# Cross-attention and a mixture layer on eight cores: the bias product moved behind the query transposes, GpSimd's first rounding behind the query remainders, idle products of TensorE paced by waits

## The chip, the cores and the metric

One Trainium2 chip, two dies of four NeuronCores. The kernel runs on all eight cores; each takes two of the sixteen batch rows, and the weights are repeated on every core. The cores exchange nothing. The time is device microseconds (us) of the slowest core, which is a little more than that core's span in the trace, since the span runs from its first to its last instruction only. Engines: TensorE (PE in the trace; PEld is its weight load), VectorE (DVE), ScalarE (ACT), GpSimd (POOL) and SyncE (SP), whose queue issues every transfer.

## The reference

For each of a core's two batch rows n (128 tokens of 256 features, and a context of 128 rows of 64 features):

```python
x = x + attention(layernorm(x), ctx, ctx) @ Wc.T + bc    # 16 query heads of 16, 4 key groups
t = layernorm(x)
probs = softmax(t @ w_router)                            # 128 experts, the best four kept
mix = p / sum(p), p = amplitude0**2 + amplitude1**2      # each expert weighs 8 bases
basis = silu(t @ w_gate) * (t @ w_up)                    # 8 bases of 128
out = x + (sum of weighted bases) @ w_down \
        + (silu(t @ shared_gate) * (t @ shared_up)) @ shared_down
```

The context serves as keys and as values; there is no projection of queries. Products whose error matters are computed in three parts: an operand is rounded to a short form ("hi"), the remainder is kept ("lo"), and hi x hi, hi x lo and lo x hi are summed.

## The kernel before, in words

Each engine has its own program, written out by hand as a list of calls; there is no scheduler. The order of the calls is the order on the engine, and semaphores are all that ties the engines together. Two batch rows, n = 0 and 1, run interleaved.

**The start.** SyncE issues x of row 0, the context, x of row 1, the bias, the projection `Wc`, then the weights of 512 KB each, all on one queue. VectorE clears tiles and computes the mean and the variance of row 0, and GpSimd, which has first copied the context into `v_ones` (`copy_values`, L336), turns the variance into 1/deviation (`rsqrt`, L326, tile `rstd`).

**Queries.** The normalised row goes into `q_parts` as rounded values (`q_hi`, L991), as remainders (`q_lo`, L998, VectorE, both inputs in SBUF) and as the rounded values once more (`q_again`, ScalarE for row 0, GpSimd L341 for row 1). TensorE transposes these (`transpose_q`, L667, four products for each half h of the heads), ScalarE or VectorE copy the result out (`qT`). Keys take the same way: `transpose_k` (L655), tile `kT`.

**Row maxima.** `max_scores(n, v)` (L680, two products for each of four units v) gives the scores, and `maxima` (VectorE, L1029, 0.65 us each in a series) reduces them into `q_parts`, so that `transpose_q_max` (L694) carries the negated maximum into the second round of products: `scores` (L709), `exps` (ScalarE, L487, tile `probs`), `values` (L728), `transpose_values` (L736), `reciprocal` and `divide` (VectorE, L1034 and L1039), `transpose_attn` (L742), `project` (L753), the residual `y` (L1061). ScalarE's list in this stretch begins with `evacuate_q_max(0, 0)` (L481) and ends with `exps(1, 3)` (L487).

**The bias.** `broadcast_bias` (TensorE, L637) multiplies a column of ones by the bias row into `ps_w`, a bank that the projection's transposes use later; `mean_of_bias` (ScalarE, L506) takes its mean, `add_bias` (VectorE, L1004, two instructions) adds it to the centred rows (`xcb`, read first by `add_projection`, L1061). `transpose_projection` (L646) waits for both `add_bias`, as it overwrites the bank.

**The mixture.** `transpose_y` (L761), `route` (L771), and 66 products of w_hi, w_lo (L789), with `tanh`, `gate`, `basis` between. The roundings `weight_hi` are made by GpSimd for two pieces (L346, 128x1024 each) and by ScalarE for three (L519), the remainders `weight_lo` by GpSimd (L352). `choose` (VectorE, L1110) gives the chosen experts, `transpose_chosen` (L778) needs them; `mix_powers` (VectorE, L1189) gives the experts' weights of the bases.

**Idle products.** `keep_warm(count, bank)` (L632) issues products of ones whose result nobody reads. Before the change there are 18 at the start of TensorE's program, ahead of the wait for the first transpose.

Of the kernel before, what the change touches and what calls it, by code (L numbers as in the profile page):

```python
# [44 lines left out]
def build(nc, x, ctx_in, wc, bc, w_router, w_gate, w_up, w_down, amplitudes, expert_scale,  # L45
# [20 lines left out]
    with ExitStack() as stack:  # L66
# [109 lines left out]
        ps_w = bank[7]  # L176
        ps_pv = [bank[1], bank[7]]
# [56 lines left out]
        def piece(t, i):  # L234
            return t[:, :, PIECES[i]:PIECES[i] + W]
# [80 lines left out]
        def _(pool):  # L316
# [80 lines left out]
            copy_values(0)  # L397
# [13 lines left out]
            weight_lo(2, 1)  # L411
            weight_lo(4, 0)
            weight_lo(4, 1)
            weight_lo(1, 0)
            rsqrt2(0)
            weight_lo(3, 0)
            split_down_lo()
            weight_lo(1, 1)
            rsqrt2(1)
            weight_lo(3, 1)  # L420
            split_shared_lo(0)
            sum_to_four(0)
            sum_to_two(0)
            sum_to_one(0)
            sum_first_half(1)
# [4 lines left out]
        def _(act):  # L430
# [72 lines left out]
            def mean_of_bias():  # L503

                act.wait_ge(bias_ps, 1)
                nc.scalar.activation(bias_share[:, :], ps_w[:, 0:D], ACT.Copy, scale=1.0 / D,  # L506
# [65 lines left out]
            evacuate_kT(0)  # L572
            evacuate_qT(0, 1)
            evacuate_kT(1)
            normalize_second()
            mean_of_bias()
# [3 lines left out]
            exps(0, 0)  # L580
            exps(0, 1)
            evacuate_q_max(0, 1)
            evacuate_wcT()
            evacuate_values(0, 0)
            exps(0, 2)
            exps(0, 3)
            split_router_hi()
            evacuate_q_max(1, 0)
            evacuate_values(0, 1)
            evacuate_q_max(1, 1)  # L590
            evacuate_attnT(0, 0)
            exps(1, 0)
            evacuate_attnT(0, 1)
            exps(1, 1)
            exps(1, 2)
# [3 lines left out]
            square_amplitudes()  # L599
            weight_hi(4)  # L600
            evacuate_values(1, 1)
            weight_hi(1)
            evacuate_attnT(1, 0)
            evacuate_attnT(1, 1)
            split_down_hi()
            copy_logits(0)
            weight_hi(3)
            tanh_shared(0)
            y_hi(1)
            tanh(0, 1)  # L610
            copy_logits(1)
            exp_logits(0)
            tanh(0, 0)
            copy_chosenT(0)
            evacuate_sT(0)
            tanh_shared(1)
            split_shared_hi(0)
# [707 lines left out]
```

## Time and profile before

| | |
|---|---|
| three runs | 52.48, 52.60 and 53.31 us, median 52.60 |
| profiled execution | 52.61 us, span 50.8 us on core 1, the slowest |
| spans of the eight cores | 47.2 to 50.8 us |
| busy share of the span on core 1 | PE 89%, DVE 66%, POOL 56%, ACT 55% |
| chain that ended last | PE 63%, DVE 12%, ACT 6%, DMA 6% |

The views are all of the same execution. "Granted clock" is the share of full speed that TensorE's clock was allowed. A row of the timeline merges instructions of one line that follow each other closely; `x2` is their count. Products of full fp32 operands are recorded as two entries each.

### The profile page before, as it was taken

To read this page: it belongs to the slowest core of one execution; us is meant where nothing else is said; L and a number is where in the kernel's file an instruction comes from. 1 tells how busy PE (TensorE), PEld (TensorE's weight loads), DVE (VectorE), ACT (ScalarE), POOL (GpSimd) and SP (SyncE) were. 2 spreads that over 40 slices of the span, in tenths; PEclk is the share of its full clock that TensorE was granted. 3 is DMA by queue.
4 is the path that set the end of the run, shared out by engine and by line. 5 is a ranking of instruction groups with operands and counts; after the bars stand their busy time and mean duration, and the time that the engine had idled before them with its cause. 6 is when DMAs were issued, how large, how long until landed. Compare 5 with 4: busy or idle time off the path is not lost.

```text
span 50.8 us, 960 instructions; the slowest of 8 cores (47.2 to 50.8 us)
## 1 busy us (share of the span) xinstructions
PE 45.0 (89%) x267; PEld 35.0 (69%) x267; DVE 33.7 (66%) x122; ACT 28.1 (55%) x66; POOL 28.4 (56%) x38
## 2 busy tenths in 40 slices
PE   3997499999899998899899999997999999999700
PEld 3662488759699593774296887883887788999400
DVE  2972768889987797304354089799889987880520
ACT  4803760774395999696995775564672641502000
POOL 3103604369999975900059999998640088880000
PEclk9999999999999999999999999999999999999999
DMA  0425899999988300000000000000000000000032
GB/s 0 131 68 179 100 163 190 339 393 408 364 243 260 111 6 13 0 0 0 6 0 0 0 0 0 0 0 0 0 0 0 0 13 0 0 0 0 0 120 86
DMA packets 3734, 4.06 MB, mean 80 GB/s; under 512 B 785, under 2 KB 2706, under 8 KB 3730
## 3 DMA queue, kind: packets, MB, share of 16 engines
q1 hardware_dynamic: 3730, 4.01, 26.9%
q8 instruction: 2, 0.03, 0.3%
q14 instruction: 2, 0.02, 0.1%
HBM read 3.75 MB, written 0.26 MB: 79 GB/s over the span
## 4 chain that ended last, share of the span: by engine, by line
PE 63%; DVE 12%; ACT 6%; DMA 6%; issue 4%; POOL 2%; SPq 1%; ACTq 0%; POOLq 0%
PE bank L789 23%; PE bank L680 7%; DMA ctx_sb<-in_ctx 6%; PE bank L667 5%; ACT probs L487 4%; PE bank L709 3%; PE bank L870 3%; DVE q_parts L1029 3%; PE bank L694 2%; PE bank L728 2%; PE bank L637 2%; PE bank L858 2%; PE bank L753 2%; PE bank L875 2%; PE bank L771 2%
## 5 line engine op out<-in xcount | busy, mean ns | idle before, releaser
L352 POOL TENSOR_TENSOR w_lo<-w_all,w_hi 128x512 fp32r<-128x512 f32 x10 | 12.7, 1286 | 4.4 <-ACT w_hi L519 4.4
L789 PE MATMUL bank<-w_hi,yT_hi 128*128 128x512 f32 (+1 forms) x22 | 9.4, 428 | 0.0
L789 PE MATMUL bank<-w_hi,yT_lo 128*128 128x512 f32 (+1 forms) x22 | 8.2, 374 | 0.0
L789 PE MATMUL bank<-w_lo,yT_hi 128*128 128x512 f32 (+1 forms) x22 | 8.2, 374 | 0.0
L1029 DVE TENSOR_REDUCE q_parts<-bank 128x4 fp32r<-128x512 f32 x8 | 5.2, 686 | 0.9 <-PE bank L680 0.7
L487 ACT ACTIVATE probs<-bank 128x512 f32<-128x512 f32 x8 | 4.7, 599 | 1.2 <-PE bank L709 1.1
L680 PE MATMUL bank<-kT,qT 128*128 128x256 f32 x16 | 4.8, 407 | 0.1
L1147 DVE SCALAR_TENSOR_TENSOR bases<-bank,coeff,gated 128x128 f32<-128x128 f32 x16 | 4.5, 343 | 0.4 <-PE bank L789 0.4
L789 PEld LDWEIGHTS bank<-w_hi,yT_lo 128*128 128x128 f32 x22 | 4.1, 188 | 0.8
L632 PE MATMUL bank<-const-bfloat16-1.0 128*128 128x256 bf16 x18 | 4.0, 414 | 0.8 <-PEq L1312 0.8
L789 PEld LDWEIGHTS bank<-w_hi,yT_hi 128*128 128x128 f32 x22 | 4.2, 189 | 0.7 <-DVE bases L1147 0.2
L789 PEld LDWEIGHTS bank<-w_lo,yT_hi 128*128 128x128 f32 x22 | 4.2, 190 | 0.4
L709 PE MATMUL bank<-q_maxT,kT 128*128 128x256 f32 x16 | 4.1, 354 | 0.0
L680 PEld LDWEIGHTS bank<-kT,qT 128*128 128x128 f32 x16 | 3.4, 272 | 0.9 <-issue 0.9
L547 ACT ACTIVATE tanh_g<-bank,rstd 128x512 f32<-128x512 f32 x4 | 2.7, 686 | 2.1 <-PE bank L789 2.1
L346 POOL TENSOR_TENSOR w_hi<-w_all,const-float32-1.0 128x1024 fp32r<-128x1024 f32 x2 | 3.8, 1938 | 0.0
L632 PEld LDWEIGHTS bank<-const-bfloat16-1.0 128*128 128x128 bf16 x18 | 2.5, 142 | 1.8 <-issue 0.7
L476 ACT ACTIVATE qT<-bank 128x512 fp32r<-128x512 f32 x3 | 1.8, 598 | 2.9 <-PE bank L667 2.9
L709 PEld LDWEIGHTS bank<-q_maxT,kT 128*128 128x128 f32 x16 | 2.8, 222 | 0.8 <-issue 0.6
L519 ACT ACTIVATE w_hi<-w_all 128x1024 fp32r<-128x1024 f32 x3 | 3.2, 1069 | 0.0
L481 ACT ACTIVATE q_maxT<-bank 128x512 fp32r<-128x512 f32 x4 | 2.4, 596 | 1.2 <-PE bank L694 1.2
L998 DVE TENSOR_TENSOR q_parts<-normed,q_parts 128x128 fp32r<-128x128 f32 x4 | 2.9, 739 | 0.2 <-ACT normed L467 0.2
(133 smaller groups left out, 102.3 us busy)
## 6 DMA issues: line engine op xcount, KB each, us to landing
w_all<-in_L_ffn_w_gate SPq DMA_DIRECT2D x2, 512.0 KB, 7.6
w_all<-in_L_ffn_w_up SPq DMA_DIRECT2D x2, 512.0 KB, 8.9
rows<-in_x SPq DMA_DIRECT2D x2, 128.0 KB, 3.1
wc_sb<-in_L_xattn_Wc SPq DMA_DIRECT2D x1, 256.0 KB, 4.6
w_all<-in_L_ffn_shared_w_gate SPq DMA_DIRECT2D x1, 256.0 KB, 7.7
w_all<-in_L_ffn_shared_w_up SPq DMA_DIRECT2D x1, 256.0 KB, 8.7
down_sb<-in_L_ffn_shared_w_down SPq DMA_DIRECT2D x1, 256.0 KB, 7.4
out<-out_sb SPq DMA_DIRECT2D x2, 128.0 KB, 1.8
```

Of the source, the lines that this page charges most:

```text
L346: nc.gpsimd.tensor_tensor(piece(w_hi, i), piece(w_all, i), nc.const_aps.tensor(1.0, [P, KC, W], F32), ALU.mult).then_inc(w_hi_done[i], 1)
L352: nc.gpsimd.tensor_tensor(piece(w_lo, i)[:, c, :], piece(w_all, i)[:, c, :], f32(piece(w_hi, i)[:, c, :]), ALU.subtract).then_inc(w_lo_don ...
L487: nc.scalar.activation(probs[n][v][:, :, :].rearrange("t x s -> t (x s)"), ps_score[v % 2][:, :], ACT.Exp, scale=SCORE_SCALE).then_inc(pro ...
L519: nc.scalar.activation(piece(w_hi, i), piece(w_all, i), ACT.Copy).then_inc(w_hi_done[i], 1)
L547: nc.scalar.activation(tanh_g[half][n][:, :], ffn_bank(n, "gate", half)[:, :], ACT.Tanh, scale=rstd2[n][:, 1:2]).then_inc(tanh_done[half][ ...
L632: nc.tensor.matmul(dst[:, 0:W // 2], ones[:, 0:P], ones[:, 0:W // 2], start=True, stop=True)
L680: t = nc.tensor.matmul(ps_max[p][:, 2 * T * j:2 * T * (j + 1)], qT[n][:, h, 2 * p + j, :], kT[:, n, h, :, :].rearrange("r a t -> r (a t)") ...
L709: t = nc.tensor.matmul(ps_score[p][:, 2 * S * a:2 * S * (a + 1)], kT[:, n, h, a, :], q_maxT[n][:, h, 2 * p:2 * p + 2, :].rearrange("r j s ...
L789: t = nc.tensor.matmul(ffn_bank(n, what, half)[:, 0:width], l[n][:, c, :], r[:, c, col:col + width], start=(c == 0 and i == 0), stop=(c == ...
L998: nc.vector.tensor_tensor(q_place(n, h, 1), half_of(normed[n], h), f32(q_place(n, h, 0)), ALU.subtract).then_inc(q_lo_done[n], 2)
L1029: nc.vector.tensor_reduce(places[:, p, :, :, 3 * DH], ps_max[p][:, :].rearrange("s (j a t) -> s j a t", a=2, t=T), AX.X, ALU.max).then_inc ...
L1147: nc.vector.scalar_tensor_tensor(out=bases[n][:, k, :], in0=src, scalar=coeff[n][:, k:k + 1], in1=gated[half][n][:, i * I:(i + 1) * I], op ...
```

## The change

The edit does four things.

1. The bias product gets a bank of its own (`ps_bias`, bank 2) and moves from behind `max_scores(0, 1)` to behind `max_scores(1, 0)`, with a wait for the last query transpose's copy. `mean_of_bias` and `add_bias` move back with it, and `transpose_projection`, no longer bound to them, moves ahead of `max_scores(0, 2)`.
2. GpSimd's `weight_hi` waits for all four increments of `q_lo_done[1]`, that is for both `q_lo` of row 1. `copy_values(0)` moves behind the first `weight_hi`, and `copy_values(1)` takes its place at the start; the pieces' order changes.
3. The idle products: 17 at the start, 3 more behind a wait for `rstd` of row 0, and five pairs between the transposes and score products; 30 in all for 18.
4. All lists are reordered, the mixture's part too.

```diff
+        ps_bias = bank[2]
...
             def weight_hi(i):
                 pool.wait_ge(w_loaded[i], 16)
+                pool.wait_ge(q_lo_done[1], 4)
...
-            copy_values(0)
+            copy_values(1)
             rsqrt(0)
...
             weight_hi(0)
-            weight_hi(2)
-            copy_values(1)
-            weight_lo(2, 0)
+            copy_values(0)
             weight_lo(0, 0)
             weight_lo(0, 1)
+            weight_hi(2)
+            weight_lo(2, 0)
...
                 pe.wait_ge(bias_loaded, 16)
-                nc.tensor.matmul(ps_w[:, 0:D], nc.const_aps.tensor(1.0, [1, P], F32), bias_row[:, :], start=True, stop=True
+                pe.wait_ge(qT_done[1][1], 2)
+                nc.tensor.matmul(ps_bias[:, 0:D], nc.const_aps.tensor(1.0, [1, P], F32), bias_row[:, :], start=True, stop=True
...
             def transpose_projection():
                 pe.wait_ge(wc_loaded, 16)
-                pe.wait_ge(bias_mean_done, 1)
-                pe.wait_ge(xcb_done, 2)
+                pe.wait_ge(ident_made, 1)
...
-            keep_warm(18, bank[3])
+            keep_warm(17, bank[5])
+            pe.wait_ge(rstd_done, 1)
+            keep_warm(3, bank[5])
             pe.wait_ge(const_made, 1)
             transpose_k(0)
+            keep_warm(2, bank[5])
             transpose_q(0, 0)
             transpose_k(1)
+            keep_warm(2, bank[5])
             max_scores(0, 0)
             transpose_q(0, 1)
             max_scores(0, 1)
-            broadcast_bias()
+            transpose_projection()
+            keep_warm(2, bank[5])
             max_scores(0, 2)
+            keep_warm(2, bank[5])
             transpose_q_max(0, 0)
+            max_scores(0, 3)
             transpose_q(1, 0)
-            max_scores(0, 3)
+            keep_warm(2, bank[5])
             transpose_q(1, 1)
...
```

**VectorE, first half of the attention stage.** Before (q_parts and xc are the queries and the centred row, qT the transposed queries, wc_sum a sum of the projection):

```order
L1021 CAST qT<-bank 128x256
L976 BN_AGGR moments<-stats 128x2
L1021 CAST qT<-bank 128x256
L980 TENSOR_SCALAR var_eps<-moments 128x1
L984 TENSOR_SCALAR xc<-rows,moments 128x256
...
L998 TENSOR_TENSOR q_parts<-normed,q_parts 128x2x4x16 x2
L1004 SCALAR_TENSOR_TENSOR xcb<-bank,bias_mean,xc 128x256 x2
L1029 TENSOR_REDUCE q_parts<-bank 128x4 x2
L1010 TENSOR_REDUCE wc_sum<-bank 128x2
```

and now:

```order
L1030 CAST qT<-bank 128x256
L993 TENSOR_SCALAR xc<-rows,moments 128x256
L989 TENSOR_SCALAR var_eps<-moments 128x1
L1030 CAST qT<-bank 128x256
...
L1007 TENSOR_TENSOR q_parts<-normed,q_parts 128x2x4x16 x2
L1038 TENSOR_REDUCE q_parts<-bank 128x4 x2
L1019 TENSOR_REDUCE wc_sum<-bank 128x2
```

The two additions of the bias have left the place between the remainders and the maxima, and the centring and the variance of row 1 stand between the two copies of qT.

**GpSimd, from the queries of row 1 on.** Before:

```order
L341 TENSOR_TENSOR q_parts<-q_parts,const-float32-1.0 128x2x4x16 x2
L346 TENSOR_TENSOR w_hi<-w_all,const-float32-1.0 128x2x512 x2
L336 COPY v_ones<-ctx_sb 128x4x16
L352 TENSOR_TENSOR w_lo<-w_all,w_hi 128x512 x3
L358 TENSOR_TENSOR router_lo<-router_sb,router_hi 128x256
```

and now:

```order
L342 TENSOR_TENSOR q_parts<-q_parts,const-float32-1.0 128x2x4x16 x2
L348 TENSOR_TENSOR w_hi<-w_all,const-float32-1.0 128x2x512
L337 COPY v_ones<-ctx_sb 128x4x16
L354 TENSOR_TENSOR w_lo<-w_all,w_hi 128x512 x2
L348 TENSOR_TENSOR w_hi<-w_all,const-float32-1.0 128x2x512
L354 TENSOR_TENSOR w_lo<-w_all,w_hi 128x512
L360 TENSOR_TENSOR router_lo<-router_sb,router_hi 128x256
```

The copy of the context that stands here is now that of row 0, behind one rounding; before it was that of row 1, behind two.

**TensorE, from the idle products to the queries' maxima.** Before:

```order
L632 MATMUL bank<-const-bfloat16-1.0 128x256 x18
L655 MATMUL bank<-ident_r,k_parts 128x128 x4
L667 MATMUL bank<-ident_r,q_parts 128x128 x4
L655 MATMUL bank<-ident_r,k_parts 128x128 x4
L680 MATMUL bank<-kT,qT 128x256 x2
L667 MATMUL bank<-ident_r,q_parts 128x128 x4
L680 MATMUL bank<-kT,qT 128x256 x2
L637 MATMUL bank<-bias_row,const-float32-1.0 128x256
L680 MATMUL bank<-kT,qT 128x256 x2
L694 MATMUL bank<-ident_r,q_parts 128x128 x4
```

and now:

```order
L634 MATMUL bank<-const-bfloat16-1.0 128x256 x20
L657 MATMUL bank<-ident_r,k_parts 128x128 x4
L634 MATMUL bank<-const-bfloat16-1.0 128x256 x2
L669 MATMUL bank<-ident_r,q_parts 128x128 x4
L657 MATMUL bank<-ident_r,k_parts 128x128 x4
L634 MATMUL bank<-const-bfloat16-1.0 128x256 x2
L682 MATMUL bank<-kT,qT 128x256 x2
...
L648 MATMUL bank<-ident_f,wc_sb 128x128 x4
L634 MATMUL bank<-const-bfloat16-1.0 128x256 x2
L682 MATMUL bank<-kT,qT 128x256 x2
L634 MATMUL bank<-const-bfloat16-1.0 128x256 x2
L696 MATMUL bank<-ident_r,q_parts 128x128 x4
```

The bias product is gone from here, the four transposes of the projection have come, and four of the five pairs of idle products stand in this piece.

## Rows read from the trace of the kernel before

**Rows 1.** Spans and granted clock of all cores.

```profile
core 0: 48.9 us, clock 0.964
core 1: 50.8 us, clock 0.999
...
core 3: 47.2 us, clock 1.000
```

**Rows 2.** Timeline, core 1: start us, us, engine, line, operation [idle before <-releaser].

```profile
4.80 0.56 POOL L326 TENSOR_TENSOR rstd<-var_eps,neg_half 128x1 f32<-128x1 f32 x1
...
10.79 2.29 DVE L998 TENSOR_TENSOR q_parts<-normed,q_parts 128x128 fp32r<-128x128 f32 x2 [0.23 <-ACT normed L467]
11.00 3.84 POOL L346 TENSOR_TENSOR w_hi<-w_all,const-float32-1.0 128x1024 fp32r<-128x1024 f32 x2
13.01 0.86 DVE L1004 SCALAR_TENSOR_TENSOR xcb<-bank,bias_mean,xc 128x256 f32<-128x256 f32 x2
```

**Rows 3.** Timeline, core 3, the same lines.

```profile
4.47 0.56 POOL L326 TENSOR_TENSOR rstd<-var_eps,neg_half 128x1 f32<-128x1 f32 x1
...
9.78 0.54 DVE L998 TENSOR_TENSOR q_parts<-normed,q_parts 128x128 fp32r<-128x128 f32 x2 [0.28 <-ACT normed L467]
...
10.82 3.75 POOL L346 TENSOR_TENSOR w_hi<-w_all,const-float32-1.0 128x1024 fp32r<-128x1024 f32 x2 [0.84 <-DMA w_all<-in_L_ffn_w_gate]
```

**Rows 4.** Line L998 on core 1: duration ns min/median/max.

```profile
L998 DVE TENSOR_TENSOR q_parts<-normed,q_parts x4: 292/344/1977, 5.9 to 11.1; 128x128 fp32r<-128x128 f32 x4
```

**Rows 5.** Timeline, core 1, TensorE.

```profile
0.78 4.00 PE L632 MATMUL bank<-const-bfloat16-1.0 128*128 128x256 bf16 x18 [0.78 <-PEq L1312]
...
5.79 0.72 PE L655 MATMUL bank<-ident_r,k_parts 128*128 128x128 f32 x4 [1.02 <-POOL k_parts L330]
...
9.57 1.22 PE L637 MATMUL bank<-bias_row,const-float32-1.0 1*128 1x256 f32 x2
...
13.19 0.72 PE L667 MATMUL bank<-ident_r,q_parts 128*128 128x128 f32 x4
...
14.26 1.05 PE L646 MATMUL bank<-ident_f,wc_sb 128*128 128x128 f32 x4
```

**Rows 6.** Timeline, core 3, TensorE; the last row is 22 us later.

```profile
5.46 0.50 PE L655 MATMUL bank<-ident_r,k_parts 128*128 128x128 f32 x4 [0.69 <-POOL k_parts L330]
...
31.73 0.33 PE L778 MATMUL bank<-ident_f,chosen 128*128 128x128 f32 x1 [0.38 <-DVE chosen L1110]
```

**Rows 7.** Core 6, stretch 10 to 15 us: busy (x count) by engine, PEclk, DMA.

```profile
10.00:15.00 5.00, 4.22 (x24) 3.96 (x24) 4.51 (x8) 2.55 (x6) 5.00 (x5) 0.51 1.05 320
```

**Rows 8.** Timeline, core 6, TensorE.

```profile
11.71 0.72 PE L667 MATMUL bank<-ident_r,q_parts 128*128 128x128 f32 x4 [0.78 <-issue]
```

**Rows 9.** Timeline, core 1, ScalarE: the bias, then the stretch's first and last row.

```profile
10.82 0.38 ACT L506 ACTIVATE bias_share<-bank 128x256 f32<-128x256 f32 x1 [0.16 <-PE bank L637]
11.11 0.19 ACT L506 ACTIVATION_READ_ACCUMULATOR bias_share<-bank 128x1 f32 x1
...
12.08 0.60 ACT L481 ACTIVATE q_maxT<-bank 128x512 fp32r<-128x512 f32 x1 [0.78 <-PE bank L694]
...
23.72 0.60 ACT L487 ACTIVATE probs<-bank 128x512 f32<-128x512 f32 x1 [0.39 <-PE bank L709]
```

**Rows 10.** Core 1: that stretch, and the mixture's; PE, PEld, DVE, ACT, POOL busy.

```profile
12.10:24.30 12.20, 11.66 (x86) 8.80 (x84) 8.04 (x19) 9.71 (x22) 8.61 (x8) 1.00 0.39 124
25.50:48.00 22.50, 22.13 (x125) 18.24 (x125) 16.14 (x70) 11.37 (x28) 15.29 (x16) 1.00 0.00 1
```

**Rows 11.** Core 3: ScalarE's stretch.

```profile
10.00:20.80 10.80, 10.08 (x86) 7.31 (x86) 7.28 (x20) 9.69 (x23) 9.58 (x8) 1.00 0.68 215
```

**Rows 12.** Timeline, core 3, VectorE in the mixture.

```profile
29.82 0.87 DVE L1189 TENSOR_SCALAR mix<-power,power_rec,escale 128x8 f32<-128x8 f32 x1
```

**Rows 13.** Timeline, core 3, GpSimd.

```profile
29.38 1.29 POOL L352 TENSOR_TENSOR w_lo<-w_all,w_hi 128x512 fp32r<-128x512 f32 x1
```

**Rows 14.** Line L515 on core 1: duration ns min/median/max.

```profile
L515 ACT ACTIVATE amp_sq<-amp x1: 227/227/227, 24.7 to 24.7; 128x16 f32<-128x16 f32 x1
```

More of the change, by code:

```diff
@@ L424, in _ @@
             sum_to_one(0)
+            split_shared_lo(0)
             sum_first_half(1)
@@ L572, in _ @@
             evacuate_kT(0)
+            evacuate_kT(1)
             evacuate_qT(0, 1)
-            evacuate_kT(1)
             normalize_second()
-            mean_of_bias()
             evacuate_q_max(0, 0)
@@ L580, in _ @@
             exps(0, 0)
+            evacuate_q_max(0, 1)
             exps(0, 1)
-            evacuate_q_max(0, 1)
             evacuate_wcT()
+            exps(0, 2)
             evacuate_values(0, 0)
-            exps(0, 2)
             exps(0, 3)
+            evacuate_q_max(1, 0)
+            mean_of_bias()
+            evacuate_values(0, 1)
             split_router_hi()
-            evacuate_q_max(1, 0)
-            evacuate_values(0, 1)
+            exps(1, 0)
+            evacuate_attnT(0, 0)
             evacuate_q_max(1, 1)
-            evacuate_attnT(0, 0)
-            exps(1, 0)
             evacuate_attnT(0, 1)
             exps(1, 1)
+            square_amplitudes()
             exps(1, 2)
@@ L598, in _ @@
             y_hi(0)
[L599 removed]
+            evacuate_values(1, 1)
             weight_hi(4)
[L601 removed]
+            evacuate_attnT(1, 0)
+            copy_logits(0)
+            evacuate_attnT(1, 1)
             weight_hi(1)
[L603 to L604 removed]
+            weight_hi(3)
+            exp_logits(0)
             split_down_hi()
[L606 to L607 removed]
+            tanh(0, 0)
             tanh_shared(0)
             y_hi(1)
+            copy_logits(1)
+            evacuate_sT(0)
+            copy_chosenT(0)
             tanh(0, 1)
[L611 to L615, printed above, removed]
+            exp_logits(1)
+            copy_chosenT(1)
             tanh_shared(1)
+            tanh(1, 0)
             split_shared_hi(0)
[L618 removed]
+            tanh(1, 1)
             evacuate_sT(1)
[L620 to L621 removed]
             split_shared_hi(1)
[L623 removed]
             evacuate_zT(0)
@@ L920, in _ @@
             route(0)
-            gate(0, 1, 0)
             transpose_values(1, 1)
@@ L1208, in _ @@
             q_lo(0, 0)
+            stats_of(1)
             q_lo(0, 1)
-            stats_of(1)
+            moments_of(1)
             evacuate_qT_first(0)
-            moments_of(1)
+            center(1)
+            variance(1)
             evacuate_qT_first(1)
-            variance(1)
-            center(1)
             maxima(0, 0)
@@ L1221, in _ @@
             q_lo(1, 1)
-            add_bias(0)
-            add_bias(1)
             maxima(0, 2)
@@ L1262, in _ @@
             invert_powers()
+            reciprocal(1, 1)
+            divide(1, 1)
+            mean_of_inputs(1)
+            best_logits(0)
+            mix_powers()
+            keep_four(0)
+            negate_top(0)
+            mean_of_residual(1)
+            add_projection(1)
+            mark_four(0)
+            stats2_of(1)
+            gate_shared(0)
+            half_reciprocal(0)
+            y_lo(1)
+            choose(0)
+            moments2_of(1)
             shared_basis(0)
-            mix_powers()
-            variance2(1)
-            gate(0, 1)
-            choose(0)
             best_logits(1)
             gate(0, 0)
+            variance2(1)
+            guard_sum(0)
+            keep_four(1)
+            gate(0, 1)
+            half_reciprocal(1)
             negate_top(1)
-            guard_sum(0)
-            half_reciprocal(1)
             invert_sum(0)
+            mark_four(1)
             weigh(0)
+            choose(1)
+            for k in range(0 * HALF_K, (0 + 1) * HALF_K):
+                basis(0, k)
+            for k in range(1 * HALF_K, (1 + 1) * HALF_K):
+                basis(0, k)
+            guard_sum(1)
             gate_shared(1)
             shared_basis(1)
-            keep_four(1)
-            mark_four(1)
-            for k in range(0 * HALF_K, (0 + 1) * HALF_K):
-                basis(0, k)
-            choose(1)
-            for k in range(1 * HALF_K, (1 + 1) * HALF_K):
-                basis(0, k)
             gate(1, 0)
-            guard_sum(1)
             invert_sum(1)
```

84 lines of the change are left out of this document (34 added, 50 removed).

## The prediction

> **What bounds the kernel now.** I read the spans of the cores first. The time is that of the slowest of eight cores, and they differ by 3.6 us though all do the same work: core 1 takes 50.8 us, core 3 47.2 us [rows 1]. So the first question is what core 3 is spared. The profiled execution took 52.61 us, 1.8 us over the span of core 1, and equals the median of the three runs, 52.60 us. Sums are made on core 1 and get these 1.8 us.
>
> The timeline of VectorE and GpSimd gives the largest part. On core 1 the two remainders `q_lo` of row 1 take 2.29 us together, on core 3 0.54 us [rows 2, 3]. One of them is to blame: of four instructions of this line three take about 0.3 us and one 1.977 us [rows 4]. It runs while GpSimd makes its first `weight_hi`, 11.00 to 12.94 us (half of 3.84), and ends with it. On core 3 the weights landed later, `weight_hi` began at 10.82 us, and the remainders were through at 10.32 us [rows 3]. So a two-input operation of VectorE was held until GpSimd's was over; that costs 2.29 - 0.54 = 1.75 us, and it hits the cores whose weights land early.
>
> TensorE's rows give the second part. Four transposes take 0.72 us on core 1 at 5.79 us and at 13.19 us, and 0.50 us on core 3 at 5.46 us [rows 5, 6]. The granted clock reads 0.999 on core 1 [rows 1], yet core 6 shows the same 0.72 us in a stretch in which its granted clock is 0.51, that is at 1.2 GHz [rows 7, 8]. Core 1 was therefore at the lower level too, before the record's first mark. TensorE had worked there until 4.78 us on idle products and then stood still for 1.02 us [rows 5]. Core 3 had also had a gap, 0.69 us, and ran at 2.4 GHz after it.
>
> The stretch behind that is ScalarE's. From `evacuate_q_max(0, 0)` at 12.08 us to the end of `exps(1, 3)` at 24.32 us [rows 9] it is busy 9.71 of 12.20 us, on core 3 9.69 of 10.80 us [rows 10, 11]. Core 1 loses 1.4 us there as idle time, behind the held remainder and behind slow products. From 25.5 us on TensorE is busy 22.13 of 22.50 us [rows 10], so the mixture is TensorE's and can give little.
>
> **The change, part by part, on core 1.**
>
> *The wait before weight_hi.* It takes the overlap away, so the 1.75 us on VectorE go. GpSimd starts its rounding when the remainders end, about 1 us later than now. Behind it on GpSimd are the copy of the context for row 0 and the remainders of the weights. The copy's reader, `values(0, 0)`, comes after `exps(0, 1)`, 3 us into ScalarE's stretch; one rounding of 1.92 us and a copy of 0.24 us end before it. Cost: nothing, unless the weights land late (below).
>
> *The bias.* VectorE loses the 0.86 us of `add_bias` [rows 2] between the remainders and the maxima and does it later, beside a stretch in which it is busy 8.04 of 12.20 us [rows 10]. TensorE loses a product of 1.22 us [rows 5] and gets the projection's four transposes, 1.05 us, for it: even. ScalarE's `mean_of_bias`, 0.38 + 0.19 = 0.57 us, moves from in front of its stretch into it [rows 9], and so do the squares of the amplitudes, 0.23 us [rows 14].
>
> *The idle products.* 18 of them take 4.00 us, 0.222 us each at 1.2 GHz [rows 5], half of that at 2.4. Three stand before the first key transpose. They start when `rstd` is there (5.36 us) and end at 6.03 us instead of 5.79: 0.24 us late. The first two pairs push the first `max_scores` back by 0.44 us each where the clock is low, less 0.3 us of waits now standing there. The centring and the variance, 0.44 us in all, come between the two copies of qT and push it once more. Later pairs fill waits for the maxima in part. What they can give is the clock: TensorE would be busy from 5.4 us on with hardly a gap. I take the rise at about 10 us. Then `evacuate_q_max(0, 0)` starts at 11.9 us, 0.2 us earlier than now, since all that stands behind the rise goes at half the price. Bounds: 10.7 us if the clock is high from the start (5.5 us after `rstd` as on core 3, whose stretch begins at about 10.0 us [rows 11], and 0.4 us for the later qT), and 13.7 us if it doesn't rise (13 products, 2.9 us, less 1.3 us of waits they fill).
>
> *ScalarE's stretch.* Its work becomes 9.7 + 0.57 + 0.23 = 10.5 us. With no idle time that is the length; with core 3's 1.1 us of idle time it is 11.6 us. The maxima come 1.75 + 0.86 us earlier relative to it, so nearly every input lies ready: I take 10.8 us against 12.25 us now, a gain of 1.45 us.
>
> *The mixture.* TensorE's one wait of note, 0.38 us for `choose` [rows 6], goes: `choose` and the exponentials it reads move ahead of the gates, and the two products' worth of work that stood between are placed behind it. The remainders of the weights are one after another on GpSimd and each is ready at least 0.8 us before its product by my count from the rows, so no new wait. Bounds: 0 and -0.4 us; I take -0.4.
>
> Sum: 50.8 - 0.2 - 1.45 - 0.4 = 48.75 us, and with 1.8 us **50.5 us**.
>
> At the clock the Trainium skill speaks against so large a term: "TensorE: Matmul & The Clock Gate", in the part on the HAM clock gate, puts the penalty of the ramp below 1% of a typical kernel's span. By that figure, an estimate of 0.5 us at most for the whole ramp, the sum would be about 51 us. The rows here decide for more: 0.22 us on every four transposes, and more than ten such groups lie before 14 us.
>
> **The rivals.**
>
> *All cores at the higher clock from the start.* For it: core 3 had a gap of 0.69 us and was at 2.4 GHz all the same. Against: eight cores have to do it in one run, and the gap before `rstd` stays. Core 1 then ends as core 3 does, later by its later `rstd` (4.80 against 4.47 us), shorter by 0.4 us: 47.2 + 0.33 - 0.4 + 0.2 for ScalarE's added work = 47.3 us, 49.1 us in time.
>
> *ScalarE's stretch keeps its gaps.* The new order of its list puts the bias and the squares before `exps(1, *)`; if it waits as core 3 does, the stretch takes 11.6 us and the gain falls by 0.8 us: 51.3 us.
>
> *Idle products delay, and the clock stays low (slower).* They only pay if the clock rises before ScalarE's stretch begins. Should some core stay at 1.2 GHz through it, the stretch starts at 13.7 us, 1.6 us late, and takes 10.5 us of work and 1.4 us of slow TensorE's idle time instead of the held remainder's, 11.9 us for 12.25: 50.8 + 1.6 - 0.35 - 0.4 = 51.7 us, 53.5 us in time, and 54.3 us where the low level reaches into the mixture. It decides from about 13.2 us as start. For it: core 1 stood at 1.2 GHz until after 13.19 us though TensorE was busy there nearly all the time. Against: core 3, where idle products ran up to 4.8 us too, was high after a shorter gap, and the change shortens every gap.
>
> *Another operation is held by GpSimd.* `mix_powers`, on eight elements, takes 0.87 us on core 3 and ends with a `weight_lo` of GpSimd [rows 12, 13]: it was held as well. It now stands ahead of the second row's residual `y`, again among remainders of 1.29 us, and could be held 1.3 us. The rule of the skill's "SBUF — State Buffer", in the part on the two sides of SBUF, is that the pair of ports shared by the two engines goes to whichever starts first, for the whole instruction. Only what exceeds the slack of `y`, about 1.5 us, would be paid: 0.3 us, 50.8 us. The same price has a late landing of the weights, with the copy for `values(0, 0)` behind it.
>
> *The change moves nothing.* Some core is slow for a reason not seen in core 1: 52.4 us.
>
> **How the numbers follow.** Forecast (50.0 to 51.0 us) 0.46; high clock everywhere 0.17; ScalarE's gaps 0.17; held operation or late weights 0.06; nothing 0.06; slower 0.08. Two per cent, about what a measurement of this kernel can tell, is 51.55 us. Faster: 0.46 + 0.17 + 0.06 and 0.11 of ScalarE's case, 0.80; slower than 53.65 us 0.05; the rest, 0.15, is within. The range reaches from 49.0 us, below the high-clock case, to 52.0 us, above ScalarE's; beyond lie the last two cases, 0.14.
>
> **What would show it.** Right: the longest instruction of `q_lo` near 0.3 us on every core; GpSimd's first `weight_hi` directly behind the last remainder; four transposes at 0.50 us before 10 us on most cores; ScalarE busy over 95% between the two rows named; spans of the cores closer than 3.6 us. Wrong: a 0.72 us group of transposes behind 12 us on the slowest core; idle time of ScalarE over 1 us in its stretch, ended by TensorE; a wait of TensorE for `v_ones` or for remainders of weights in the mixture.

## The result and the profile after

The changed kernel takes 50.21 us (median of six executions, 49.82 to 50.44) where the kernel before takes 52.7 us beside it: a ratio of 0.951, 95% interval 0.945 to 0.958. The profiled execution took 49.97 us. Medians here and below are of all executions of a kernel; ratios and their intervals leave out, as far as enough others are left, the executions that are over 1.5% above the kernel's fastest or in which a die shows a lowered clock.

Spans of the cores, changed kernel, to hold against [rows 1]:

```profile
core 0: 45.9 us, clock 1.000
core 1: 47.8 us, clock 0.996
...
core 3: 45.7 us, clock 1.000
...
core 7: 47.7 us, clock 1.000
```

The slowest core fell from 50.8 to 47.8 us, the fastest from 47.2 to 45.7; they now differ by 2.1 us.

Timeline of core 1, TensorE and GpSimd's `rstd`, against [rows 2, 5] (start us, us, engine, line, operation, count, idle time before it and what ended it):

```profile
4.90 0.56 POOL L327 TENSOR_TENSOR rstd<-var_eps,neg_half 128x1 f32<-128x1 f32 x1
...
5.52 0.82 PE L634 MATMUL bank<-const-bfloat16-1.0 128*128 128x256 bf16 x3 [0.96 <-POOL rstd L327]
5.99 0.81 PE L657 MATMUL bank<-ident_r,k_parts 128*128 128x128 f32 x4
...
8.91 0.67 PE L669 MATMUL bank<-ident_r,q_parts 128*128 128x128 f32 x4
...
9.90 0.60 PE L648 MATMUL bank<-ident_f,wc_sb 128*128 128x128 f32 x4
...
10.94 0.53 PE L696 MATMUL bank<-ident_r,q_parts 128*128 128x128 f32 x4
```

Four transposes take 0.67 to 0.82 us until 8.91 us and 0.53 us from 10.94 us on; the projection's take 0.60 us where they took 1.05 [rows 5]. So the clock rose from 1.2 to 2.4 GHz at about 9.7 us. Before it was still low at 14.26 us. What did not change is the standstill ahead of `rstd`, 0.96 us.

VectorE, GpSimd and ScalarE on the same core, against [rows 2, 9]:

```profile
10.90 0.71 DVE L1007 TENSOR_TENSOR q_parts<-normed,q_parts 128x128 fp32r<-128x128 f32 x2
...
11.06 0.40 POOL L342 TENSOR_TENSOR q_parts<-q_parts,const-float32-1.0 128x128 fp32r<-128x128 f32 x1 [0.55 <-DVE q_parts L1000]
...
11.57 0.60 ACT L483 ACTIVATE q_maxT<-bank 128x512 fp32r<-128x512 f32 x1 [0.90 <-PE bank L696]
...
11.76 1.89 POOL L348 TENSOR_TENSOR w_hi<-w_all,const-float32-1.0 128x1024 fp32r<-128x1024 f32 x1 [0.29 <-DVE q_parts L1007]
...
20.58 1.32 ACT L489 ACTIVATE probs<-bank 128x512 f32<-128x512 f32 x2
...
23.16 0.30 PE L773 MATMUL bank<-router_hi,yT_hi 128*128 128x128 f32 x1
```

The two remainders take 0.71 us instead of 2.29. ScalarE's stretch runs from 11.57 to 21.90 us, 10.33 us instead of 12.24 [rows 9]. Busy time in that stretch and in the mixture, the columns as in [rows 10]:

```profile
11.57:21.90 10.33, 10.15 (x86) 7.33 (x85) 7.37 (x20) 9.96 (x25) 9.59 (x8) 1.00 0.65 186
23.16:47.80 24.64, 21.81 (x125) 18.33 (x125) 15.80 (x67) 11.38 (x27) 15.23 (x16) 0.99 0.03 11
```

ScalarE (fourth) is busy 9.96 of 10.33 us, TensorE (first) 10.15. From the first product of `route` to the end it is 24.64 us; in the kernel before 50.8 - 25.48 = 25.32 us (core 1):

```profile
25.48 0.30 PE L771 MATMUL bank<-router_hi,yT_hi 128*128 128x128 f32 x1
```

So the 3.0 us of core 1 are 0.6 in the start of the stretch (against `rstd`, which came 0.1 us later), 1.9 in its length and 0.7 in the mixture, less 0.1 us each for `rstd` and for a longer way from the last `exps` to `route`.

Core 7 is another case. Its ScalarE and TensorE:

```profile
20.72 0.21 ACT L517 ACTIVATE amp_sq<-amp 128x16 f32<-128x16 f32 x1 [2.32 <-DMA escale<-in_L_ffn_expert_scale]
20.84 1.07 ACT L489 ACTIVATE probs<-bank 128x512 f32<-128x512 f32 x2
...
21.96 0.64 PE L730 MATMUL bank<-probs,v_ones 128*32 128x256 f32 x8 [2.01 <-ACT probs L489]
```

It had the higher clock from its first transposes and would have ended as core 3 did. But `square_amplitudes`, moved ahead of `exps(1, 2)`, waits for the transfer of `escale`; ScalarE stands for 2.32 us behind it, and the core ends at 47.7 us.

### The profile page after: what moved, and what is told of

It reads as the page before. It is cut to its first block, busy times and chain, and to the rows that moved or that the text cites. A ratio compares the mean times of both kernels' runs of the same rounds, so it can differ in the third digit from the quotient of the medians.

```text
span 47.8 us, 987 instructions; the slowest of 8 cores (45.7 to 47.8 us)
## 1 busy us (share of the span) xinstructions
PE 43.2 (90%) x279; PEld 34.3 (72%) x279; DVE 31.6 (66%) x122; ACT 27.9 (58%) x66; POOL 28.2 (59%) x38
## 4 chain that ended last, share of the span: by engine, by line
PE 77%; DMA 7%; DVE 6%; issue 2%; POOL 2%; SPq 1%; POOLq 0%
PE bank L791 30%; DMA ctx_sb<-in_ctx 7%; PE bank L682 6%; PE bank L634 5%; PE bank L755 4%; PE bank L730 4%; PE bank L711 3%; PE bank L773 3%; PE bank L669 3%; PE bank L872 3%; DVE q_parts L1038 2%; PE bank L657 2%; PE bank L860 2%; PE bank L877 2%; DVE xcb L1013 2%
## 5 line engine op out<-in xcount | busy, mean ns | idle before, releaser
L634 PE MATMUL bank<-const-bfloat16-1.0 128*128 128x256 bf16 x30 | 7.1, 389 | 1.5 <-PEq L1321 0.8
L634 PEld LDWEIGHTS bank<-const-bfloat16-1.0 128*128 128x128 bf16 x30 | 3.4, 132 | 3.1 <-POOL rstd L327 1.2
L711 PE MATMUL bank<-q_maxT,kT 128*128 128x256 f32 x16 | 3.5, 316 | 0.0
L682 PEld LDWEIGHTS bank<-kT,qT 128*128 128x128 f32 x16 | 2.8, 220 | 0.9 <-issue 0.7
L377 POOL TENSOR_TENSOR rstd<-var,neg_half 128x2 f32<-128x2 f32 x2 | 1.4, 698 | 3.0 <-DVE var L1090 3.0
L382 POOL TENSOR_TENSOR sum<-bases 128x512 f32<-128x512 f32 x1 | 1.3, 1294 | 2.7 <-DVE bases L1156 2.7
L1142 DVE SCALAR_TENSOR_TENSOR gated<-tanh_g,bank 128x512 f32<-128x512 f32 x4 | 2.7, 680 | 0.0
```

The costliest lines, as they stand in the source:

```text
L634: nc.tensor.matmul(dst[:, 0:W // 2], ones[:, 0:P], ones[:, 0:W // 2], start=True, stop=True)
L682: t = nc.tensor.matmul(ps_max[p][:, 2 * T * j:2 * T * (j + 1)], qT[n][:, h, 2 * p + j, :], kT[:, n, h, :, :].rearrange("r a t -> r (a t)") ...
L711: t = nc.tensor.matmul(ps_score[p][:, 2 * S * a:2 * S * (a + 1)], kT[:, n, h, a, :], q_maxT[n][:, h, 2 * p:2 * p + 2, :].rearrange("r j s ...
L1142: nc.vector.scalar_tensor_tensor(out=gated[half][n][:, :], in0=tanh_g[half][n][:, :], scalar=1.0, in1=ffn_bank(n, "gate", half)[:, :], op0 ...
```

## The experiments

For the slow and the fast cores the same four terms are compared throughout: `rstd` to the first `evacuate_q_max` (start), from there to the end of `exps(1, 3)` (stretch), `route` to the end (mixture), and whether the first transposes take 0.5 us (higher clock) or 0.7 us and more (lower). Each kernel is given beside the kernel before in the same series. The changed kernel itself reads 0.951 in one series and 0.941 in another, so a difference of 0.01 between ratios of two series decides nothing; there the rows have to.

**The wait alone.** The kernel before, and

```
             def weight_hi(i):
                 pool.wait_ge(w_loaded[i], 16)
+                pool.wait_ge(q_lo_done[1], 4)
```

> The kernel before with one line added: GpSimd waits for row 1's second remainder ahead of weight_hi. Nothing else is moved. Theory (the held remainder is a term of its own): the longest q_lo falls from 1.98 to about 0.3 us, the maxima behind it come up to 1.75 us earlier, and ScalarE's 1.4 us of idle time in its stretch mostly goes; about 51.4 us beside 52.7. Rival (the clock is what bounds the slow cores; the held remainder only lies beside slow products of TensorE): the remainder is short but the gain stays below 0.4 us, 52.3 us or more.

Measured: 53.24 us beside 53.19; the ratio is 1.011, interval 1.002 to 1.019, so there is no gain. Core 5, a slow one:

```profile
L999 DVE TENSOR_TENSOR q_parts<-normed,q_parts x4: 278/292/395, 6.5 to 11.7; 128x128 fp32r<-128x128 f32 x4
...
14.15 0.60 ACT L477 ACTIVATE qT<-bank 128x512 fp32r<-128x512 f32 x1 [0.42 <-PE bank L668]
...
15.98 0.60 ACT L488 ACTIVATE probs<-bank 128x512 f32<-128x512 f32 x1 [0.68 <-PE bank L710]
```

The first row is minimum, median and maximum of the four remainders in ns: none is held. But ScalarE still waits, for transposes and score products at the lower clock. Its wait for the last qT is 0.42 us against 0.83 on core 1 of the kernel before:

```profile
14.01 0.60 ACT L476 ACTIVATE qT<-bank 128x512 fp32r<-128x512 f32 x1 [0.83 <-PE bank L667]
```

The stretch takes 11.5 us against 12.1 on cores 4 and 7 of the kernel before. (Core 6 took 12.3 us and is the slowest. Its first four transposes had taken 0.50 us; it was at the lower clock from about 7.5 us until past 17 us. Why it rose later than any core in the profile before is open.) So on a slow core the held remainder costs at most 0.6 us, not 1.75, and the median shows none of it. Part of the 0.6 us is the clock: core 2 of the kernel before, whose clock rose as long after the start as that of cores 5 and 7 here, took 11.75 us with the held remainder, 0.25 us more than they. The reader of the remainder is `transpose_q(1, 1)` on TensorE, and its slow products ahead of that are hardly finished sooner: it starts 8.04 us after `rstd` on core 5, 8.39 us on core 1 of the kernel before. The rival holds.

**The change without its wait.**

```
             def weight_hi(i):
                 pool.wait_ge(w_loaded[i], 16)
-                pool.wait_ge(q_lo_done[1], 4)
```

> The changed kernel without the wait ahead of weight_hi. Theory: on the cores whose weights land early a remainder takes about 2 us again, the maxima of row 0's last heads come late, ScalarE idles 1 to 1.5 us; about 51.5 us beside 50.2. Rival: with the bias's sums gone from behind the remainders VectorE has 0.86 us of room more and TensorE is the bound; 50.6 us or less.

Measured: 50.04 us, ratio 0.944, interval 0.937 to 0.951. The wait does nothing here that the time shows. The rival's time holds, but the rows give another reason than its own. Core 1 of the kernel before, beside [rows 2], and core 4 of this one, on which the weights are there in time:

```profile
10.29 0.28 DVE L991 TENSOR_SCALAR q_parts<-xc,rstd 128x128 fp32r<-128x128 f32 x1
10.64 0.40 POOL L341 TENSOR_TENSOR q_parts<-q_parts,const-float32-1.0 128x128 fp32r<-128x128 f32 x1 [0.62 <-DVE q_parts L991]
```

```profile
10.86 0.28 DVE L999 TENSOR_SCALAR q_parts<-xc,rstd 128x128 fp32r<-128x128 f32 x1
11.05 0.72 DVE L1006 TENSOR_TENSOR q_parts<-normed,q_parts 128x128 fp32r<-128x128 f32 x2
...
11.22 0.40 POOL L342 TENSOR_TENSOR q_parts<-q_parts,const-float32-1.0 128x128 fp32r<-128x128 f32 x1 [0.40 <-DVE q_parts L999]
...
11.57 1.94 POOL L347 TENSOR_TENSOR w_hi<-w_all,const-float32-1.0 128x1024 fp32r<-128x1024 f32 x1
```

GpSimd's second `q_again` waits for VectorE's `q_hi(1, 1)`, and `weight_hi` follows it. In both kernels `weight_hi` starts 0.71 us after `q_hi(1, 1)` does (11.00 - 10.29 and 11.57 - 10.86 us), and in both `q_hi(1, 1)` comes right ahead of the remainders. What differs is ScalarE's `normed`, which the remainders read. Before, they waited 0.23 us for it [rows 2], and the second one began at 11.11 us, 0.1 us behind `weight_hi`. Now it lies ready, and the second one begins at 11.25 us, 0.3 us ahead of `weight_hi`. In ScalarE's new list the second copy of kT no longer stands between the copy of qT and `normed`. So the reordering removed the overlap already; the added wait is a safeguard. This is read from the rows; no run moves that one copy alone. No theory of mine had it.

**The change without the paced idle products.** `keep_warm(18)` at the start, the wait for `rstd` and all 13 paced products out.

```
-            keep_warm(17, bank[5])
-            pe.wait_ge(rstd_done, 1)
-            keep_warm(3, bank[5])
+            keep_warm(18, bank[5])
...
-            keep_warm(2, bank[5])
```

> The changed kernel with its 18 idle products in one go at the start and none of the 13 paced ones. Theory (the idle products raise the clock on slow cores at about 10 us instead of 14): on the slow cores four transposes take 0.72 us until past 12 us, the first evacuate_q_max starts at much the same time (the products that delay are gone too), but the stretch behind it has slow products; 50.9 us. Rival A (they mostly delay): 49.8 us, faster than the changed kernel. Rival B (the clock is the main part of the gain): 51.7 us or more.

Measured: 50.96 us, ratio 0.962, interval 0.954 to 0.971, as the theory has it. Core 3, the slowest (the row at 12.45 us is eight transposes):

```profile
6.50 0.72 PE L657 MATMUL bank<-ident_r,k_parts 128*128 128x128 f32 x4 [1.73 <-POOL k_parts L331]
...
11.43 0.67 PE L696 MATMUL bank<-ident_r,q_parts 128*128 128x128 f32 x4
...
12.45 1.18 PE L669 MATMUL bank<-ident_r,q_parts 128*128 128x128 f32 x8
...
14.02 0.45 PE L696 MATMUL bank<-ident_r,q_parts 128*128 128x128 f32 x4
```

The clock was low until past 13 us. The stretches are 10.3 to 10.7 us, but for core 2, which waits 0.9 us for `escale`. The idle products are worth 0.9 us of some 2.5, against the kernel without its wait, run beside it. (By the ratios of two series, 0.962 and 0.951, it is 0.6 us, and their intervals overlap.)

**The idle products alone.** The kernel before with the 13 paced products at the same places.

```
-            keep_warm(18, bank[3])
+            keep_warm(17, bank[5])
+            pe.wait_ge(rstd_done, 1)
+            keep_warm(3, bank[5])
...
             transpose_k(0)
+            keep_warm(2, bank[5])
             transpose_q(0, 0)
...
```

> The kernel before with only the idle products paced: 17, the wait for rstd, 3, and five pairs at the places next to the same products as in the changed kernel; the bias stays where it was, no wait on GpSimd. Theory: the clock of the slow cores rises at about 10 us, but the held remainder still stands in the way of the maxima, so little is gained; 52.3 us. Rival (the clock is the main part): 51.2 us or less. Rival (they delay): 53.2 us.

Measured: 52.64 us beside 53.19, ratio 0.990, interval 0.986 to 0.995. Core 3, at the higher clock:

```profile
9.65 2.24 DVE L1005 TENSOR_TENSOR q_parts<-normed,q_parts 128x128 fp32r<-128x128 f32 x2 [0.29 <-ACT normed L467]
...
11.99 0.50 PE L667 MATMUL bank<-ident_r,q_parts 128*128 128x128 f32 x4 [0.85 <-issue]
...
12.59 0.60 ACT L476 ACTIVATE qT<-bank 128x512 fp32r<-128x512 f32 x1 [1.30 <-PE bank L667]
```

Here the held remainder stands in the open. It ends at 11.89 us, and TensorE starts on it at 11.99 us after 0.85 us of idle time (the view names no releaser for it); ScalarE waits 1.30 us behind that, and the stretch takes 12.29 us, though every product is fast. Its cores 1 and 5, whose weights landed later so that no remainder was held, take 10.6 us.

**Wait and idle products, all else as before.** Both edits above on the kernel before.

> The kernel before with both the wait ahead of weight_hi and the paced idle products, all else as before. Theory (the two depend on each other: at the lower clock the held remainder lies beside slow products, at the higher one it stands alone, 12.3 us of ScalarE's stretch against 10.6): together they give more than the sum of the two alone (nothing, and 1%); about 50.9 us, 3% below the kernel before. Rival (the terms add): 52.1 us or more.

Measured: 51.07 us beside 52.81, ratio 0.971, interval 0.964 to 0.977: 1.7 us by the medians and 1.5 by the ratio, where the two alone gave nothing and 0.55. The remainders of core 1:

```profile
9.15 0.54 DVE L1006 TENSOR_TENSOR q_parts<-normed,q_parts 128x128 fp32r<-128x128 f32 x2 [0.29 <-ACT normed L468]
```

The stretch by clock and remainder, in us, in the profiled executions of the four kernels:

| | remainder held | free |
|---|---|---|
| lower clock at its start | 12.1 to 12.2 (before, cores 1, 4, 7) | 11.5 (wait alone, cores 5, 7) |
| higher clock | 12.3 (idle products alone, cores 2, 3, 4, 7) | 10.6 (both, all cores) |

Either alone leaves the other in the way. The rest of the reordering ahead of the mixture takes the stretch from 10.6 to the changed kernel's 10.3 us, and the start on a core of higher clock from 5.7 to 5.5 us after `rstd`.

**The old order of the mixture.** The changed kernel up to `values(1, 0)`, `exps(1, 3)`, `mean_of_inputs(0)` and `weight_lo(2, 1)`; behind these the lists of the kernel before, on TensorE for instance

```
             transpose_values(1, 0)
             route(0)
+            gate(0, 1, 0)
             transpose_values(1, 1)
             transpose_attn(1, 0)
...
             transpose_attn(1, 1)
             project(1, 0)
+            shared_in(0, 0)
+            project(1, 1)
+            shared_in(0, 1)
+            gate(0, 1, 1)
+            transpose_y(1)
             gate(0, 0, 1)
-            project(1, 1)
...
```

> The changed kernel up to values(1, 0) on TensorE, exps(1, 3) on ScalarE, mean_of_inputs(0) on VectorE and weight_lo(2, 1) on GpSimd; from there on all four engines have the order of the kernel before. Theory (the mixture gains by its own order, whatever lies ahead): from the first product of route to the end 25.3 us on every core again instead of 24.6, and TensorE's wait for choose of 0.4 us is back; 50.8 us. Rival (the mixture gains since its inputs come earlier): 24.7 us in the mixture, 50.2 us in all.

Measured: 50.59 us, ratio 0.960, interval 0.953 to 0.967. Core 0, its mixture and the wait:

```profile
23.33:48.60 25.27, 22.15 (x125) 18.24 (x125) 16.71 (x71) 11.31 (x28) 15.29 (x16) 1.00 0.03 11
...
33.15 0.33 PE L780 MATMUL bank<-ident_f,chosen 128*128 128x128 f32 x1 [0.38 <-DVE chosen L1119]
```

All eight cores take 25.3 to 25.4 us again: 0.65 us belong to the mixture's own order, as the theory has it. Some 0.3 to 0.4 us of it are the wait for `choose`, which the changed kernel has on no core. The rest shows as 21.81 us of busy TensorE instead of 22.15 for the same 125 entries; which products overlap better I have not traced.

**The bias in its old place.** The changed kernel with the product behind `max_scores(0, 1)`, `mean_of_bias` ahead of the first `evacuate_q_max`, the projection's transposes behind `scores(0, 0)`, and on VectorE

```
             q_lo(1, 1)
+            add_bias(0)
+            add_bias(1)
             maxima(0, 2)
...
             maxima(1, 3)
-            add_bias(1)
-            add_bias(0)
```

> The changed kernel with the bias where the kernel before has it: its product behind max_scores(0, 1), its mean ahead of the first evacuate_q_max, its two sums of 0.43 us on VectorE directly behind the remainders, the transposes of the projection behind scores(0, 0). Theory (VectorE's 0.86 us stand in front of the maxima that ScalarE waits for): ScalarE's stretch is 10.8 to 11.2 us instead of 10.3, its start as now or 0.3 us later; 50.9 us. Rival (VectorE has that much to spare since no remainder is held): 50.2 us.

Measured: 50.23 us, ratio 0.951, interval 0.943 to 0.958; by the time the rival holds. By the rows it doesn't quite. Core 3, high from the start:

```profile
12.11 0.60 ACT L483 ACTIVATE q_maxT<-bank 128x512 fp32r<-128x512 f32 x1 [0.32 <-PE bank L696]
...
16.23 0.38 ACT L494 ACTIVATE valuesT<-bank 128x256 f32<-128x256 f32 x1 [0.42 <-PE bank L730]
```

These two gaps are new. The stretch takes 10.6 us instead of 10.3 and begins 5.8 us after `rstd` instead of 5.5: about 0.5 us on a core of equal clock. The time doesn't show it, and the profiled execution had no core that stayed low past 6 us, so how often a core comes low weighs more in the time than this term. What the move of the bias is worth in the time stays open, between nothing and 0.5 us.

**What makes a core slow.** The next four try the two causes that the changed kernel's trace leaves: the standstill ahead of `rstd`, and `escale`. First the changed kernel once more as their measure.

> The changed kernel once more, as the measure for the three runs beside it. Expected 50.2 us. A core whose rstd comes late (above 4.6 us) is at the lower clock until 9 to 10 us and ends 1 to 2 us behind the others; it sets the time.

Measured: 50.13 us beside 52.64 (0.941, interval 0.930 to 0.953). Its cores with `rstd` between 4.6 and 5.0 us fall into both groups: 1, 4, 6 and 7 low until 8.8 to 10.1 us, 3 and 5 high. So a late `rstd` makes the low clock likely, not certain.

The granted clock shows a second way to be slow, which no expectation above has: a core can run its first transposes at the higher level and fall back. Core 0 of the kernel before, columns as in [rows 7]:

```profile
5.00:11.00 6.00, 4.50 (x34) 3.36 (x32) 5.49 (x14) 4.13 (x11) 3.12 (x4) 1.00 0.96 247
11.30:14.50 3.20, 3.07 (x17) 3.10 (x18) 2.88 (x8) 1.57 (x3) 3.20 (x4) 0.50 0.98 300
```

In the profiled executions 11 of 24 cores did so where no idle products are paced (cores 0, 2, 5, 6 of the kernel before; 0, 4, 6, 7 with the wait alone; 0, 5, 7 of the changed kernel without them), and one of 64 in the eight executions with the pairs and 17 products at the start. So the pairs go with a clock that no longer falls; whether every pair is needed for it no run tells.

The start is filled further:

```
-            keep_warm(17, bank[5])
+            keep_warm(26, bank[5])
```

> The changed kernel with 26 idle products instead of 17 ahead of the wait for rstd, so that TensorE is busy until about 5.7 us instead of 4.6. Theory (a standstill of about 1 us ahead of rstd is what leaves a core at the lower level until 9 to 10 us): the late cores run at the higher level from their first transposes, their first evacuate_q_max comes 5.6 us after rstd instead of 6.9, the early cores lose up to 1 us that they have to spare; 49.3 us. Rival (what the engine did before 5 us doesn't decide): the late cores stay low, the products delay the others as well, 50.4 us or more.

Measured: 49.42 us (six executions, 49.26 to 49.87), 0.7 us below the changed kernel beside it (49.31 to 50.38). The shortest times are alike; what is gone are the longer ones. So the ratio to the kernel before, 0.939 (interval 0.933 to 0.944), is not clear of the changed kernel's 0.941, and the gain rests on the medians and on the rows. Spans, and TensorE of core 0, whose `rstd` came as late as 5.35 us:

```profile
core 0: 47.1 us, clock 1.000
core 1: 46.2 us, clock 0.991
...
core 5: 47.1 us, clock 1.000
...
5.97 0.51 PE L634 MATMUL bank<-const-bfloat16-1.0 128*128 128x256 bf16 x3 [0.65 <-POOL rstd L327]
6.35 0.50 PE L657 MATMUL bank<-ident_r,k_parts 128*128 128x128 f32 x4
```

All eight cores have transposes of 0.50 to 0.54 us from the first on. Core 0 starts its stretch 5.53 us after `rstd` (core 1 of the changed kernel 6.67, of the kernel before 7.28). Core 5 pays for it, its `rstd` came at 3.96 us and its first transposes stood behind idle products until 6.45 us, and it ends at 47.1 us, no later than core 0. More idle products would leave it nothing to spare.

The same 26, and none of the 13 paced ones:

```
-            keep_warm(17, bank[5])
-            pe.wait_ge(rstd_done, 1)
-            keep_warm(3, bank[5])
+            keep_warm(26, bank[5])
...
-            keep_warm(2, bank[5])
```

> The changed kernel with 26 idle products at the start, no wait for rstd and none of the 13 paced ones. Theory (the standstill ahead of rstd decides the clock, the pairs between the products do nothing once it is high): every core at the higher level from its first transposes, the spans as with 26 and the pairs, 49.4 us. Rival (the pairs are needed to bring the clock up or hold it): some cores show four transposes at 0.72 us until 9 us or later; 50.3 us.

Measured: 49.51 us beside 52.81 (0.939, interval 0.932 to 0.946), the same as with the pairs. One core of eight had one group at 0.69 us, and on none did the clock fall back. The pairs do nothing once the start is filled. Its slowest cores, 0 and 5, were slow through the other cause; core 5:

```profile
20.40 0.21 ACT L517 ACTIVATE amp_sq<-amp 128x16 f32<-128x16 f32 x1 [1.80 <-DMA escale<-in_L_ffn_expert_scale]
```

That cause, taken away in the changed kernel:

```
             exps(1, 1)
-            square_amplitudes()
             exps(1, 2)
...
             y_hi(0)
+            square_amplitudes()
             evacuate_values(1, 1)
```

> The changed kernel with ScalarE's square_amplitudes back behind exps(1, 3) and y_hi(0), where the kernel before had it. Theory: the wait of 2.3 us that core 7 of the changed kernel had there, for the transfer of escale, goes; that core ended at 47.7 us, no later than the cores with a late clock, so the time gains little: 50.1 us, but no core shows a gap of ScalarE ended by a DMA in its stretch. Rival (in most executions some core waits there and is the slowest): 49.6 us.

Measured: 50.09 us beside 50.13; the ratios, 0.932 (0.922 to 0.942) and 0.941 (0.930 to 0.953), overlap. No difference is shown. The wait for the DMA is gone, but on every core another stands there, as on core 4:

```profile
20.43 0.60 ACT L489 ACTIVATE probs<-bank 128x512 f32<-128x512 f32 x1 [0.45 <-PE bank L711]
```

With the squares and the wait that they fill taken out, ScalarE meets the score products' bank; the stretch is 10.6 us instead of 10.3, and the way to `route` 0.1 us shorter. So it costs 0.2 us on every core to spare some core 1 to 2 us now and then.

> The changed kernel with both edits: 26 idle products at the start and square_amplitudes late. Theory: 49.1 us, since with the clock mended the wait for escale would be what makes the slowest core in some executions. Rival (the wait for escale is rare): the same as with the idle products alone.

Measured: 49.84 us (49.63 to 50.08; ratio 0.946, interval 0.941 to 0.951), 0.4 us above the 26 idle products alone. The theory for it is wrong: the 0.2 us more in front of `route` reach the slowest core. In the profiled execution `route` to the end also took 24.9 to 25.1 us on all cores instead of 24.6, but not by the mixture: its last product comes 21.8 us after the first of `route` in both. The transfer of the results lands later; core 4 with 26 idle products alone, and with both edits:

```profile
DMA to landing us min/median/max: 1.8/1.8/1.8
```

```profile
DMA to landing us min/median/max: 2.2/2.3/2.3
```

Cores 6 and 7 of the changed kernel's second profile show the same late landing, so it need not be the edit's; of the 0.4 us between the two kernels the rows give the edit 0.2.

## Why the prediction came out as it did

The time and the direction were right; the working behind them was right in part only. That the time fits within 0.3 us is luck in part: the gain on core 1 was 3.0 us, not 2.05, and two things outside the sum made up for 0.6 us of that (under "Sum").

- **The held remainder, step "the wait before weight_hi": failed.** I took VectorE's delay, 2.29 - 0.54 = 1.75 us, as what the change gives back, the added wait as its cause, and let much of the 1.45 us of ScalarE's stretch rest on it. The wait alone gives nothing, and without it the changed kernel is as fast, since there the remainders begin before `weight_hi` by themselves. The delay on VectorE was real, but the price of a stall is the idle time of its reader. TensorE's transposes of q at 13.19 us [rows 5] had slow products ahead of them, so a slow core paid 0.6 us at most. At the higher clock it is 12.3 - 10.6 = 1.7 us. The two are worth little alone and much together.
- **The clock, step "the idle products": right in place, too small in effect.** Rise at about 10 us forecast, 9.7 measured; start of the stretch 11.9 forecast, 11.57 measured. But I booked it with 0.2 us at the start only, while the higher clock in the stretch behind it is worth 11.5 - 10.6 = 0.9 us. That a core can fall back from the higher clock, as four did in the kernel before, I had no term for. And the count of "more than ten" slow groups before 14 us is wrong: on core 1 there are seven groups of four transposes, 0.22 us each. By the figure of the Trainium skill, "TensorE: Matmul & The Clock Gate", in the part on the HAM clock gate, the ramp costs below 1% of a typical span; the rows here disagree: 7.28 us from `rstd` to the stretch at the lower clock on core 1 against 5.52 us at the higher on core 3, 1.76 us, is 3.5% of core 1's span before.
- **ScalarE's stretch: forecast 10.8 us, bounds 10.5 to 11.6, measured 10.33, below the bounds.** I added 0.57 and 0.23 us to a busy time of 9.7 us read between gaps. Back to back, instructions of ScalarE overlap: two copies of qT of 0.60 us take 1.13 us in the changed kernel's trace, and the same work that was 9.7 us took 9.51 us in the kernel with wait and idle products. With the additions it is 9.96 us.
- **The bias**: even on TensorE, forecast. Its 0.86 us on VectorE are worth at most 0.5 us.
- **The mixture: forecast -0.4, measured -0.65 to -0.7.** The wait for `choose` went as said, 0.38 us; the remaining 0.3 us were not foreseen.
- **Sum**: 48.75 us forecast, 47.8 measured on core 1, 0.95 us less. What lies around the span was 2.2 us instead of 1.8, and the median was 0.2 us above the profiled execution; neither was foreseen, and so the time came out within 0.3 us.
- **The marks**: weight_hi behind the last remainder, four transposes at 0.50 us before 10 us on most cores (five of eight), ScalarE busy over 95% (96%, but 80% on core 7), cores closer than 3.6 us, no wait of TensorE for `v_ones` or remainders: as said. The longest remainder is 0.51 us, not 0.3: the second `q_again` of GpSimd, 0.40 us, holds it as the larger rounding did. And one step was missed altogether: the squares of the amplitudes were given 0.23 us of ScalarE and no thought to their inputs, the transfer of `escale`, which cost core 7 2.3 us. It changed no median that the runs can show, since cores with a late clock end as late.
- **The rivals**: "all cores at the higher clock" (49.1 us) is what 26 idle products make of the kernel, 49.4 us. `mix_powers` was not held (0.40 us instead of 0.87 [rows 12]). ScalarE's stretch kept no gaps (10.3 us), and no core stayed at the lower clock through it.

## To carry to other kernels

Price a stall by what its reader loses, read at the reader, and ask which second cause hides it: two causes on one path must be removed together, and each alone can test as worthless. Where TensorE idles ahead of its first real work on an input whose arrival varies from core to core, fill the whole of that gap on the latest core; idle products that the early cores must sit through cost nothing while those have time to spare. When an operation is moved forward in an engine's list, follow its inputs to their transfers too, and on all cores.

## What the runs showed of the hardware

- One program on eight cores: `rstd` starts between 3.7 and 5.6 us over all the runs, and cores that differ by 0.2 us in it can differ in the clock for the next 3 to 5 us of one execution. With 26 idle products at the start, 23 of 24 cores in three profiled executions were at 2.4 GHz by their first transposes.
- A core that has reached 2.4 GHz can fall back to 1.2 GHz a few us later, in the middle of the attention stage (core 0 of the kernel before, granted clock 1.00 from 5 to 11 us and 0.50 from 11.3 to 14.5 us): 11 of 24 cores without paced idle products, one of 64 with them.
- Each of the two transfers of the results, 128 KB, took 1.7 to 1.9 us from issue to landing on most cores and 2.0 to 2.4 us on others, with the same kernel (core 0 and cores 6 and 7 of the changed kernel's second profile: 1.8 and 2.2 to 2.4 us). Those two cores take 25.1 us from `route` to the end instead of 24.6.
- The transfer of `escale`, 0.5 KB issued behind some 3.3 MB of other inputs, landed 7.0 to 9.7 us after its issue on six cores, 10.3 on core 1 and 11.1 on core 7; on core 7 its issue alone held SyncE for 3.15 us:

```profile
9.62 3.15 SPq L307 DMA_DIRECT2D escale<-in_L_ffn_expert_scale  x1
```

- An operation of VectorE with two SBUF inputs is held by GpSimd's operations of 0.40 us as by those of 1.9 us, in each case until 0.15 us behind the end of GpSimd's (0.51 us instead of 0.28, and 1.98 us).
